# A different order of TensorE's work in causal attention, with the odd heads' normalising on another engine

## The diff under test

The list of steps is written anew. In each pair there are three places for the groups that use bank 7, at most one group in each: between the two parts of the odd head's exponentials, after the turn of the odd head before, and after the turn of the even head. The scores of both heads of a pair are one step: their matmuls alternate head by head, and both sets have to be free before the first. The odd head's exponentials are two steps of two activations each. The odd heads' multiplies by the reciprocal sums go from VectorE to GpSimd, with factors and semaphores of their own, and so does the sum of the two halves of x (`whole`), which is one instruction for four.

```diff
-    others = {u: [] for u in range(PAIRS)}
-    adds = {0: [("load", 1)], 1: []} if not last else {}
-    others[0] += [("v", 0, TB - 1, 0)]
-    others[1] += [("v", 0, 0, 1), ("v", 0, 1, 1)]
-    others[2] += [("v", 0, 2, 1)]
-    others[3] += [("v", 0, 3, 1)]
+    places = {u: [None, None, None] for u in range(PAIRS)}
+    places[0][0] = ("v", 0, TB - 1, 0)
+    places[1] = [("v", 0, i, 1) for i in range(3)]
+    places[2][0] = ("v", 0, 3, 1)
+    places[6][2] = ("out", 0, 0, 0)
+    places[7][2] = ("out", 0, 1, 0)
     if not first:
-        others[0][:0] = [("out", -1, i, 0) for i in (2, 3)]
-        others[2][:0] = [("out", -1, i, 1) for i in (0, 1)]
-        others[3][:0] = [("out", -1, 2, 1)]
-        others[4] += [("out", -1, 3, 1)]
-    others[6] += [("out", 0, 0, 0)]
-    others[7] += [("out", 0, 1, 0)]
+        places[0][1:] = [("out", -1, i, 0) for i in (2, 3)]
+        places[2][1:] = [("out", -1, i, 1) for i in (0, 1)]
+        places[4][1] = ("out", -1, 2, 1)
+        places[5][2] = ("out", -1, 3, 1)
+    at_start, at_end = {}, {}
     if not last:
-        adds[1] += [("moments", 1)]
-        adds[2] = [("norm", 1)]
-        others[3] += [("turn_x", 1, k) for k in range(KC)]
-        others[4] += [("qk", 1, 0, t) for t in range(2)]
-        others[5] += [("qk", 1, 1, t) for t in range(2)]
-        others[6] += [("v", 1, i, 0) for i in (0, 1)]
-        others[7] += [("v", 1, 2, 0)]
+        at_start[0] = [("load", 1)]
+        at_end[0] = [("whole", 1)]
+        at_end[1] = [("moments", 1)]
+        at_end[2] = [("norm", 1)]
+        places[3] = [("turn_x", 1, 0), ("turn_x", 1, 1), ("qk", 1, 0, 0)]
+        places[4][0], places[4][2] = ("qk", 1, 0, 1), ("qk", 1, 1, 0)
+        places[5][:2] = [("qk", 1, 1, 1), ("v", 1, 0, 0)]
+        places[6][0] = ("v", 1, 1, 0)
+        places[7][0] = ("v", 1, 2, 0)
     order = []
 
-    def turn(d, h, u):
-        return [("turn", d, h), ("copy", d, h, u)]
+    def place(u, k):
+        return [places[u][k]] if places[u][k] else []
 
     for u in range(PAIRS):
         h = 2 * u
         pair = [(0, u - 2)] if u >= 2 else [] if first else [(-1, u - 2 + PAIRS)]
-        before = turn(0, h - 1, u) if u else [("skip",)] if first else turn(-1, HEADS - 1, u)
-        early, late = others[u][:1], others[u][1:]
-        order += [("score", 0, h), ("score", 0, h + 1), *[("values", *p) for p in pair],
-                  ("max", 0, h), ("max", 0, h + 1), ("exp", 0, h), ("normal", 0, h), ("exp", 0, h + 1),
-                  *early, *before, *[("high", *p) for p in pair], *[("low", *p) for p in pair],
-                  *late, ("normal", 0, h + 1), *turn(0, h, u), *adds.get(u, [])]
+        odd = (0, h - 1) if u else None if first else (-1, HEADS - 1)
+        order += [("score", 0, h), *[("values", *p) for p in pair], *at_start.get(u, []),
+                  ("max", 0, h), ("max", 0, h + 1), ("exp", 0, h, 0), ("exp", 0, h, 1), ("normal", 0, h),
+                  ("exp", 0, h + 1, 0), *place(u, 0), ("exp", 0, h + 1, 1),
+                  *([("turn", *odd), ("copy", *odd, u)] if odd else [("skip",)]), *place(u, 1),
+                  *[("high", *p) for p in pair], ("normal", 0, h + 1), *[("low", *p) for p in pair],
+                  ("turn", 0, h), ("copy", 0, h, u), *place(u, 2), *at_end.get(u, [])]
     if last:
-        order += [*turn(0, HEADS - 1, PAIRS), ("skip",)]
+        order += [("turn", 0, HEADS - 1), ("copy", 0, HEADS - 1, PAIRS), ("skip",)]
         for pair in (PAIRS - 2, PAIRS - 1):
             order += [("values", 0, pair), ("high", 0, pair), ("low", 0, pair)]
         order += [("out", 0, i, 0) for i in (2, 3)] + [("out", 0, i, 1) for i in range(TB)]
@@ -793,7 +795,7 @@
...
+        if kind == "score":
+            at[(kind, *a)], at[(kind, a[0], a[1] + 1)] = n, n + 1
+            yield n, (kind, *a)
+            n += 2
+        elif kind in HOLDS_SET:
             at[(kind, *a)] = n
             yield n, (kind, *a)
             n += 1
@@ -815,7 +821,7 @@
             yield other, (kind, *a)
             other += 1
         elif kind in ("max", "exp", "normal"):
-            yield at[("score", *a)], (kind, *a)
+            yield at[("score", *a[:2])], (kind, *a)
...
+                if kind == "whole":
+                    pool.wait_ge(self.x_in, 16 * (b + 2))
+                    pool.sem_inc(self.c.waited, 1)
+                    pool.wait_ge(self.x_odd_in, 16 * (b + 2))
+                    pool.sem_inc(self.c.waited, 1)
+                    rows = self.c.x[:, bass.ds(TB * b + TB, TB), :]
+                    pool.tensor_tensor(rows, rows, m.x_odd[:], ALU.add).then_inc(self.x_whole, 1)
+                elif kind == "moments":
                     pool.wait_ge(self.var_ready, b + 2)
                     pool.tensor_tensor(m.rstd[:], m.var[:], self.c.minus_half[:, 0:TB], ALU.pow)\
                         .then_inc(self.rstd_ready, 1)
+                elif kind == "normal" and a[1] % 2:
+                    pool.wait_ge(self.factor_ready[1], SLOTS * b + (a[1] // 2 + 1))
+                    pool.sem_inc(self.c.waited, 1)
+                    self.normalise(pool, a[1]).then_inc(self.normal[1], 1)
...
-                    _, h = a
-                    for k, i in enumerate(LONGEST_FIRST):
-
+                    _, h, part = a
+                    for k in range(2 * part, 2 * part + 2):
+                        i = LONGEST_FIRST[k]
                         if k < TB - 1:
                             act.wait_ge(self.maxima, TB * (HEADS * b + h) + BANK_READ[k])
                         last = act.activation(m.rows_of(h)[:, IN_ROWS[i]:IN_ROWS[i] + (i + 1) * P],
                                               s[:, AT_QUERY[i]:AT_QUERY[i] + (i + 1) * P], ACT.Exp,
                                               bias=m.negmax[:, i, h % GH:h % GH + 1],
                                               accum_out=m.sums[:, i, h % GH:h % GH + 1])
-                    last.then_inc(self.set_free[n % 2], 1)
+                    if part == 1:
+                        last.then_inc(self.set_free[n % 2], 1)
...
+    def normalise(self, eng, h):
+
+        m = self.m
+        for i in range(TB):
+            cut = slice(IN_ROWS[i], IN_ROWS[i] + (i + 1) * P)
+            last = eng.tensor_scalar(m.rows_of(h)[:, cut], m.rows_of(h)[:, cut], m.factor[h % 2][:, i:i + 1],
+                                     None, ALU.mult)
+        return last
+
...
-                    dve.wait_ge(self.x_in, 16 * (b + 2))
-                    dve.wait_ge(self.x_odd_in, 16 * (b + 2))
-                    dve.sem_inc(self.c.waited, 1)
-                    for i in range(TB):
-                        dve.tensor_tensor(row(b, TB + i), row(b, TB + i), m.x_odd[:, i, :], ALU.add)\
-                           .then_inc(self.x_whole, 1)
-                    dve.wait_ge(self.x_whole, TB * (b + 2))
+                    dve.wait_ge(self.x_whole, b + 2)
...
-                    number = HEADS * b + h
+                    number, odd = SLOTS * b + h // 2, h % 2
                     self.wait_set(dve, b, n)
                     if not isinstance(number, int) or number:
-                        dve.wait_ge(self.normal, number)
-                    dve.reciprocal(m.factor[:], m.sums[:, :, h % GH]).then_inc(self.factor_ready, 1)
-                    dve.wait_ge(self.factor_ready, number + 1)
-                    for i in range(TB):
-                        cut = slice(IN_ROWS[i], IN_ROWS[i] + (i + 1) * P)
-                        last = dve.tensor_scalar(m.rows_of(h)[:, cut], m.rows_of(h)[:, cut], m.factor[:, i:i + 1],
-                                                 None, ALU.mult)
-                    last.then_inc(self.normal, 1)
+                        dve.wait_ge(self.normal[odd], number)
+                    dve.reciprocal(m.factor[odd][:], m.sums[:, :, h % GH]).then_inc(self.factor_ready[odd], 1)
+                    if not odd:
+                        dve.wait_ge(self.factor_ready[0], number + 1)
+                        self.normalise(dve, h).then_inc(self.normal[0], 1)
...
-        def score(s, q, k):
+        def scores(h):
 
             for i in LONGEST_FIRST:
-
-                read = nc.tensor.matmul(s[:, AT_QUERY[i]:AT_QUERY[i] + (i + 1) * P], q[:, i * P:(i + 1) * P],
-                                        k[:, 0:(i + 1) * P], start=i != 0, stop=False, skip_group_check=True)
-            for i in LONGEST_FIRST:
-                at = AT_QUERY[i] + i * P
-                last = nc.tensor.matmul(s[:, at:at + P], m.ident_b[:], m.hide_keys[:], start=False, stop=True,
-                                        skip_group_check=True)
-            return read, last
+                for k in range(2):
+                    read = nc.tensor.matmul(sets[k][:, AT_QUERY[i]:AT_QUERY[i] + (i + 1) * P],
+                                            head(m.q, h + k)[:, i * P:(i + 1) * P], head(m.k, h + k)[:, 0:(i + 1) * P],
+                                            start=i != 0, stop=False, skip_group_check=True)
```

(44 more changed lines are left out.)

## The program it belongs to

```python
xn = _layernorm(x)
q = (xn @ Wq).reshape(B, T, 16, 16).transpose(0, 2, 1, 3)
k = (xn @ Wk).reshape(B, T, 16, 16).transpose(0, 2, 1, 3)
v = (xn @ Wv).reshape(B, T, 16, 64).transpose(0, 2, 1, 3)
scores = jnp.einsum('bhqd,bhkd->bhqk', q, k) / scale
scores = jnp.where(causal, -jnp.inf, scores)
attn = jax.nn.softmax(scores, axis=-1)
ctx = jnp.einsum('bhqk,bhkd->bhqd', attn, v)
x = x + ctx.transpose(0, 2, 1, 3).reshape(B, T, 1024) @ Wo
```

## Where the time went without the edit

| what | value |
|---|---|
| time, median of 3 runs | 1644.14 us (1643.49 to 1644.17) |
| the profiled execution's own time | 1636.22 us |
| its span in the profile | 1634.4 us |
| TensorE (PE) busy | 1338.2 us, 82% of the span |
| VectorE (DVE) busy | 1011.1 us, 62% |
| ScalarE (ACT) busy | 729.2 us, 45% |
| GpSimd (POOL) busy | 481.9 us, 29% |
| chain that ended last, share of PE, DVE, ACT | 64%, 14%, 8% |

### Its profile

How to read it: one execution, slowest core, us unless ns; L and a number is a source line. 1 busy time by engine, 2 the same in 40 slices (tenths; PEclk the granted TensorE clock), 3 DMA queues, 4 the chain that set the end, 5 groups by cost and what they waited for, 6 DMA issues and landing times.

```text
span 1634.4 us, 29857 instructions
## 1 busy us (share of the span) xinstructions
PE 1338.2 (82%) x8722; PEld 1084.1 (66%) x8723; DVE 1011.1 (62%) x2597; ACT 729.2 (45%) x1870; POOL 481.9 (29%) x359
## 2 busy tenths in 40 slices
PE   3639999992589889898988989889966369999995
PEld 3628888881367667676666767667645358777775
DVE  7554444443188877777787788777857644444442
ACT  3333333332266555555655556556624243333331
POOL 7516777762000000000000000000008336666664
PEclk9999999996599999999999999999995579999998
DMA  8474444444526125070431607033016524443443
GB/s 282 141 228 66 73 76 73 75 72 106 124 57 144 38 79 103 22 158 0 118 62 56 124 0 163 16 95 60 1 46 195 161 55 66 65 65 65 65 65 46
DMA packets 103713, 143.20 MB, mean 88 GB/s; under 512 B 17520, under 2 KB 69360, under 8 KB 103664
## 3 DMA queue, kind: packets, MB, share of 16 engines
q1 hardware_dynamic: 71408, 87.46, 21.5%
q0 software_dynamic: 27648, 38.36, 14.7%
q10 hardware_dynamic: 4608, 16.78, 3.3%
HBM read 76.62 MB, written 65.94 MB: 87 GB/s over the span
## 4 chain that ended last, share of the span: by engine, by line
PE 64%; DVE 14%; ACT 8%; issue 7%; DMA 5%; POOL 2%; SPq 0%; DVEq 0%; POOLq 0%; ACTq 0%; PEldq 0%
PE psum L73 14%; PE psum L75 11%; PE psum L74 11%; PE psum L1279 7%; PE psum L1267 6%; PE psum L656 4%; ACT p_turned L1093 4%; PE psum L1216 3%; PE psum L583 2%; ACT p_rows L1083 2%; PE psum L650 2%; PE psum L576 2%; DVE negmax L1168 2%; DVE p_rows L1181 1%; DMA out_rows<-y,ids 1%
## 5 line engine op out<-in xcount | busy, mean ns | idle before, releaser
L1083 ACT ACTIVATE p_rows<-psum,negmax 128x512 f32<-128x512 f32 (+3 forms) x512 | 261.6, 537 | 80.2 <-DVE negmax L1168 80.2
L1168 DVE TENSOR_REDUCE negmax<-psum 128x1 f32<-128x512 f32 (+3 forms) x512 | 209.6, 483 | 64.0 <-PE psum L1220 63.5
L680 ACT ACTIVATE h<-psum 128x512 f32<-128x512 f32 x144 | 86.0, 597 | 352.2 <-PE psum L75 352.2
L984 POOL TENSOR_TENSOR a_rstd<-a_var,minus_half 128x4 f32<-128x4 f32 x8 | 8.1, 1012 | 652.8 <-DVE a_var L1145 652.8
L706 DVE TENSOR_TENSOR xt_lo<-psum,xt_hi 128x256 fp32r<-128x256 f32 x144 | 61.2, 425 | 222.2 <-ACT xt_hi L684 222.2
L408 POOL DMA_INDIRECT xg<-moe_xf,ids x144 | 142.0, 986 | 123.6 <-DVE ids L562 67.6
L73 PE MATMUL psum<-w_hi,ht_lo 128*128 x576 | 173.7, 302 | 0.5 <-issue 0.2
L1267 PE MATMUL psum<-ident,p_rows 128*128 128x128 f32 x1280 | 162.6, 275 | 11.0 <-ACT p_rows L1083 7.9
L1181 DVE TENSOR_SCALAR p_rows<-p_rows,factor 128x128 f32<-128x128 f32 (+3 forms) x512 | 163.2, 383 | 4.5
L1267 PEld LDWEIGHTS psum<-ident,p_rows 128*128 128x128 f32 x1280 | 146.7, 142 | 23.2 <-ACT p_rows L1083 11.3
L74 PE MATMUL psum<-w_lo,ht_hi 128*128 x576 | 160.7, 279 | 0.0
(11 more groups left out here) (162 smaller groups left out, 2978.3 us busy)
## 6 DMA issues: line engine op xcount, KB each, us to landing
staged<-in_w ACTq DMA_DIRECT2D x32, 512.0 KB, 3.7
q_rows<-q_rows_d SPq DMA_DIRECT2D x64, 192.0 KB, 8.5
k_rows<-k_rows_d SPq DMA_DIRECT2D x64, 192.0 KB, 9.1
moe_xf<-xf SPq DMA_DIRECT2D x16, 512.0 KB, 4.1
q_rows_d<-xn_or_qk SPq DMA_DIRECT2D x24, 256.0 KB
k_rows_d<-xn_or_qk SPq DMA_DIRECT2D x24, 256.0 KB
x_rows<-in_x SPq DMA_DIRECT2D x4, 1024.0 KB, 14.1
x_after_first<-x_rows SPq DMA_DIRECT2D x4, 1024.0 KB, 8.8
```

What stands on the lines that cost most here:

```text
L1083: last = act.activation(m.rows_of(h)[:, IN_ROWS[i]:IN_ROWS[i] + (i + 1) * P], s[:, AT_QUERY[i]:AT_QUERY[i] + (i + 1) * P], ACT.Exp, bias=m ...
L1168: dve.tensor_reduce(m.negmax[:, i, h % GH:h % GH + 1], s[:, AT_QUERY[i]:AT_QUERY[i] + (i + 1) * P], AX.X, ALU.max, negate=True).then_inc(s ...
```

## Forecast, written ahead of the run

TensorE was taken to set attention's period; 0.75 us of idle time and 0.4 us of score overlap per pair, 1.15 times 64, make 74 us: 1644 to 1570, predicted 1568 us, range 1528 to 1615.

## Measured

Change in run time: -5.5%.

| | before | after |
|---|---|---|
| time, median | 1643.82 us | 1551.42 us (1548.85 to 1553.22) |
| ratio | | 0.9447, 95% interval 0.9415 to 0.9480 |
| span of the profiled execution | 1634.4 us | 1547.1 us |
| PE, DVE, ACT, POOL busy | 1338.2, 1011.1, 729.2, 481.9 us | 1275.5, 924.8, 727.7, 774.5 us |

A forecast was written before the change was run, and what follows sets the result against it.

The forecast's parts named there:

- 74 us of gain by its sum: Attention's whole gain: 1.15 us per pair times 64 pairs, taken from 1644 us to give 1570.
- 0.4 us per pair: Scores of a pair: gain put on overlap of the two heads' matmuls, out of a 2.5 us step with masks.
- alternating the two heads: Score matmuls: heads in partitions 0 to 47 and 64 to 111 may overlap if alternated; 0.4 us put on it.
- 60% of about 1.3 us: TensorE's idle time per pair in attention: share expected to go by spreading bank 7's groups and cutting exponentials, 0.75 us.
- The wait of both scores for the even turn's copy: ScalarE's 1.24 us copy before the paired scores: a group of about that length covers it, except in the last batch.
- the small role: Odd heads' multiplies moved from VectorE, 79% busy, to GpSimd, 1% busy: said only to loosen the order.
- the 7 us allowed: GpSimd's multiplies for an odd head: some 7 us available before that head's turn, most of a pair later.
- The other side that was feared: GpSimd's multiplies over 9 us per head, odd turn waits: 12.6 us per pair, 1660 us; slower overall given 0.06.
- Multiplying by 64 pairs: Attention: the 1.15 us gain per pair was applied to all 64 pairs, giving 74 us.
- The period: Time from one pair of heads to the next in the middle of attention: 12.36 us, set by TensorE.

## Looking back

### Why the prediction was right, and where its sizes were off

The forecast was 1568 us, with 74 us of gain by its sum; the measured time is 1551.42 us, 92 us of gain, on the forecast's side and inside its range. Two causes carry it, as forecast, and they are about equal: TensorE runs the score matmuls of two heads at once (45 us of the 92 are lost without that), and it waits less. The first was forecast at about half of its size.

- **One half is that TensorE's work got shorter: the score matmuls of two heads run at once.** The prediction allowed 0.4 us per pair for it; this is the term that was mis-sized. Eight matmuls of two heads take 0.79 us, as long as four of one head before, so a whole head's time vanishes, not half. TensorE's busy time per batch of 8 pairs falls from 87.1 to 79.2 us, 1.0 us per pair: 0.8 us are the second head's scores, the rest is about what the masks of both heads save by standing together. With each head's four mask matmuls put back behind its own scores the kernel took 1596.81 us: 45 us of the 92 are gone, 0.7 us per pair. The Trainium skill, in "TensorE: Matmul & The Clock Gate", section "Part 3: Packing small matmuls — row/col tiling", says that small matmuls addressed to different tiles of the array run concurrently; the 0.79 us agrees.

- **It was thought to come from alternating the two heads; it doesn't.** With four matmuls of one head and then four of the other in the program the kernel took 1552.79 us, the eight matmuls 0.81 us. What counts is that no matmuls over all partitions stand between the two heads; before, masks and a wait stood there, and whether the wait alone would end the overlap was not tried. The Trainium skill, on the same page in "The mechanism", says that matmuls start and end strictly in the order of the program. This trace differs, as two matmuls of 512 columns start within 0.1 us although three others stand between them in `kernel.py`, and the measurement decides.

- **The other half is idle time, which fell as forecast.** It was put at 60% of about 1.3 us, 0.75 us per pair; per batch it went from 10.2 to 4.7 us, 0.7 us per pair. No row gave the 60%, so that it came out is in part luck. Spreading the groups of bank 7 is the reason: with the second place's groups moved to the third the kernel took 1607.96 us, 57 us of the 92 lost again, and TensorE's idle time went back to 10.5 us in a batch, half of the new waits at the bank and half at turns that nothing covered any more. The cut of the exponentials, which lets ScalarE empty the bank early, is a part of it: with the exponentials in one piece the kernel took 1574.14 us, 23 us lost, about half of that as idle time; the other half is busy time at a lower granted clock (0.96 to 0.98 in the middle batches), which fell after the longer waits. The losses in these kernels don't add to 92 us, as each part covers waits of another.

- **The wait of both scores for the even turn's copy was covered, as said, and this is what lets the pairing pay.** Paired scores alone, in the kernel before, took 1671.82 us, 28 us more than without: every pair waited 1.4 us for the copy, 88.8 us in all, against some 50 us of overlap won (0.79 us for each of 64 pairs). In the changed kernel the copy ends at 703.22 under a group that runs to 703.37.

- **VectorE and GpSimd: the small role was right, the sign was not.** The prediction said that moving the odd heads' multiplies only loosens the order. GpSimd takes 4.3 us per head (273.8 us for 64 heads), well under the 7 us allowed, and no wait of TensorE names it. But with the multiplies back on VectorE the kernel took 1542.17 us, not more than 1551.42: this part of the change gains nothing. By the trace it costs 1 us in one pair of each middle batch, where VectorE's row normalising takes 2.36 us beside GpSimd and 1.38 us without; how much of the 9 us that is stays open. The other side that was feared, an odd turn that waits for GpSimd, didn't occur. The sum of the two halves of x, which moved to GpSimd too, was not tried by itself.

- **Multiplying by 64 pairs was rough.** In the six middle batches a pair gains 1.7 us (97.3 to 83.9 us per batch), not 1.15; the first batch gains only 3.4 us (84.2 to 80.8) and the last 4.9 (71.9 to 67.0, up to the last pair's start). They have fewer groups to spread and to cover the copy with: three scores of the first batch and two of the last wait 1.4 us each, which no score of a middle batch does. (The period was given as 12.36 us; its two rows, 700.92 and 713.26, give 12.34, and a pair of a middle batch has 12.2 on average. Nothing hangs on it.)

### What to carry to other kernels

In this kernel matmuls of 48 partitions were paired at the price of one (0.79 us), as they lie in different partitions (from 0 and from 64) and no full-height matmul stands between them; so masks and the like go behind the pair. Such a pair needs all its buffers at once, so look first for independent work to put under the copy that frees the last one: without it the pairing made this kernel slower. Groups that share one PSUM bank belong between other work, not back to back (57 us here), and moving work from VectorE to GpSimd is not free help: it gained nothing here and slowed VectorE's own multiplies.

### What the runs showed of the hardware

- With the four score matmuls of one head written ahead of the other head's, the other's still start beside them, though they come four places later in `kernel.py` (both 512-column matmuls within 0.1 us, all eight in 0.81 us). With four matmuls over 128 partitions between the heads they don't: 2.19 us for the step instead of 1.34.
- VectorE's multiplies from SBUF to SBUF slow down while GpSimd multiplies there: the row normalising has a median of 714 ns per instruction in the changed kernel and 407 ns with GpSimd quiet. The Trainium skill, in "SBUF — State Buffer", section "Who interferes with whom", says that VectorE in its two-port modes contends with GpSimd for a shared pair of ports, and that whoever issues first fully blocks the other; the trace shows the delay, not the mode or who held what.
- One wait can cost twice. In the fourth pair of one batch the granted clock fell to the lower of its two levels (0.50, 1.2 GHz) for about 3 us, after TensorE had been busy for 0.00, 0.77, 0.54 and 0.32 us of four microseconds (first columns: us of the stretch and TensorE's busy time; PEclk is third from the end):

```profile
896.00:897.00 1.00, 0.00 (x0) 0.00 (x0) 1.00 (x3) 1.00 (x6) 0.00 (x0) 1.00 0.00 0
897.00:898.00 1.00, 0.77 (x7) 0.77 (x8) 0.96 (x6) 1.00 (x5) 0.00 (x0) 1.00 0.00 0
898.00:899.00 1.00, 0.54 (x5) 0.30 (x3) 1.00 (x4) 1.00 (x4) 0.00 (x0) 1.00 0.00 0
899.00:900.00 1.00, 0.32 (x2) 0.33 (x3) 1.00 (x2) 0.70 (x4) 0.00 (x0) 0.92 0.00 0
900.00:901.00 1.00, 1.00 (x7) 1.00 (x6) 1.00 (x1) 0.28 (x1) 0.00 (x0) 0.50 0.00 0
```

  That pair took 12.87 us from score to score, where the same pair of the other middle batches, with the same waits (1.4 and 1.1 us) and no fall of the clock, took 11.79 to 11.81. In an earlier batch (727.9 to 731.9 us) TensorE was busy for 0.32, 0.28, 1.00 and 0.03 us of four such microseconds, and the clock stayed at 1.00; why it fell in one batch and not in the others isn't shown. With the odd head's exponentials in one piece it fell in this pair of all six middle batches, and the pair took 13.6 to 14.5 us.
